# Six small edits to a fused attention and feed-forward block: paired transfers, PSUM evictions moved to ScalarE, row tails ordered ahead of transposes

## The diff under test

1. Stage 1a loads two tiles with one transfer and stores two with one transfer, at the odd tile.
2. In the qkv product every second PSUM eviction goes to ACT.
3. In the preparation of V every second eviction goes to ACT.
4. In `transp4a` the one eviction goes to ACT.
5. In `transp4b` the evictions of groups 1 and 3 go to ACT; all four write the resource `gqT{p}`.
6. In the loops of 4a and 4b the tail of tile t is listed before the transposes of tile t+1.

```diff
     def emit_ldx(t):
         p = t % 8
-        s.dma("sp", xin[:, p, :], x_all[t * 128:(t + 1) * 128, :],
-              writes=[f"R_xin{p}"], name=f"ldx{t}")
-
-    for t in range(8):
+        s.dma("sp", xin[:, p:p + 2, :],
+              x_all[t * 128:(t + 2) * 128, :].rearrange(
+                  "(a p) c -> p a c", p=128),
+              writes=[f"R_xin{p}", f"R_xin{p + 1}"], name=f"ldx{t}")
+
+    for t in range(0, 8, 2):
         emit_ldx(t)
...
-        s.dma("pool", lnx_scr[t * 128:(t + 1) * 128, :], lnx[:, p, :],
-              reads=[f"lnx{p}"], writes=[f"lnxs.{t}"], name=f"spl{t}")
-        if t + 8 < NT:
-            emit_ldx(t + 8)
+        if t % 2 == 1:
+            s.dma("pool", lnx_scr[(t - 1) * 128:(t + 1) * 128, :].rearrange(
+                "(a p) c -> p a c", p=128), lnx[:, p - 1:p + 1, :],
+                reads=[f"lnx{p - 1}", f"lnx{p}"],
+                writes=[f"lnxs.{t - 1}", f"lnxs.{t}"], name=f"spl{t}")
+        if t % 2 == 1 and t + 7 < NT:
+            emit_ldx(t + 7)
...
+                eng_e = "dve" if dj % 2 == 0 else "act"
...
+                    s.add("act", (lambda q, djl=djl, bi=bi, sp_=sp_: q.copy(
+                        stg[:, sp_, djl, :], bank(bi))),
+                        reads=[PB[bi]], writes=[f"stg{sp_}"],
+                        name=f"eqkv{st}_{dj}")
...
+            if sk % 2 == 0:
...
+            else:
+                s.add("act", (lambda q, sp_=sp_, sk=sk, tb=tb: q.copy(
+                    Vtm[:, sp_ * 8 + sk, :], bank_bf(tb))),
+                    reads=[PB[tb]], writes=["Vtm"], name=f"evV{sp_}_{sk}")
...
-        s.add("dve", (lambda q, p=p: q.tensor_copy(
+        s.add("act", (lambda q, p=p: q.copy(
             kqT[:, p, :, :], bank_bf(6).rearrange("x (a b) -> x a b",
                                                   a=8, b=128))),
             reads=[PB[6]], writes=[f"kqT{p}"], name=f"ekq{t}")
...
         mm4a(t)
+        tail4a(t)
         if t + 1 < NTO:
             transp4a(t + 1)
-        tail4a(t)
...
-            s.add("dve", (lambda q, g4=g4, tb=tb, p=p: q.tensor_copy(
-                gqT[:, p, g4 * 8:(g4 + 1) * 8, :].rearrange(
-                    "x a b -> x (a b)"),
-                bank_bf(tb))),
-                reads=[PB[tb]], writes=[f"gqT{p}"], name=f"egq{t}_{g4}")
+            if g4 % 2 == 0:
+                s.add("dve", (lambda q, g4=g4, tb=tb, p=p: q.tensor_copy(
+                    gqT[:, p, g4 * 8:(g4 + 1) * 8, :].rearrange(
+                        "x a b -> x (a b)"),
+                    bank_bf(tb))),
+                    reads=[PB[tb]], writes=[f"gqT{p}"], name=f"egq{t}_{g4}")
+            else:
+                s.add("act", (lambda q, g4=g4, tb=tb, p=p: q.copy(
+                    gqT[:, p, g4 * 8:(g4 + 1) * 8, :].rearrange(
+                        "x a b -> x (a b)"),
+                    bank_bf(tb))),
+                    reads=[PB[tb]], writes=[f"gqT{p}"], name=f"egq{t}_{g4}")
...
         mm4b(t)
+        tail4b(t)
         if t + 1 < NTO:
             transp4b(t + 1)
-        tail4b(t)
```

More of the change, by code:

```diff
@@ L701, in _build @@
                               reads=["dummy1k"], writes=["dbgdummy"], name="dbgl2")
-                s.add("dve", (lambda q, djl=djl, bi=bi, sp_=sp_: q.tensor_copy(
-                    stg[:, sp_, djl, :], bank(bi))),
-                    reads=[PB[bi]], writes=[f"stg{sp_}"], name=f"eqkv{st}_{dj}")
+                eng_e = "dve" if dj % 2 == 0 else "act"
+                if eng_e == "dve":
+                    s.add("dve", (lambda q, djl=djl, bi=bi, sp_=sp_:
+                                  q.tensor_copy(
+                        stg[:, sp_, djl, :], bank(bi))),
[3 more added lines that the diff above has]
+                    s.add("act", (lambda q, djl=djl, bi=bi, sp_=sp_: q.copy(
+                        stg[:, sp_, djl, :], bank(bi))),
+                        reads=[PB[bi]], writes=[f"stg{sp_}"],
+                        name=f"eqkv{st}_{dj}")
             if dbg and st == 0 and g == 0:
@@ L793, in _build @@
                     name=f"trV{sp_}_{sk}_{cj}")
-            s.add("dve", (lambda q, sp_=sp_, sk=sk, tb=tb: q.tensor_copy(
-                Vtm[:, sp_ * 8 + sk, :], bank_bf(tb))),
-                reads=[PB[tb]], writes=["Vtm"], name=f"evV{sp_}_{sk}")
+            if sk % 2 == 0:
+                s.add("dve", (lambda q, sp_=sp_, sk=sk, tb=tb: q.tensor_copy(
+                    Vtm[:, sp_ * 8 + sk, :], bank_bf(tb))),
+                    reads=[PB[tb]], writes=["Vtm"], name=f"evV{sp_}_{sk}")
+            else:
+                s.add("act", (lambda q, sp_=sp_, sk=sk, tb=tb: q.copy(
+                    Vtm[:, sp_ * 8 + sk, :], bank_bf(tb))),
+                    reads=[PB[tb]], writes=["Vtm"], name=f"evV{sp_}_{sk}")
     s.barrier("bar_P3")
```

## The program it belongs to

```python
x = L0_attn_x                                  # (8, 4096, 1024) f32
# attention half
h  = layernorm(x)
xa = h @ (W_attn + lora_A @ lora_B).T          # (8, 4096, 3072)
xa = (xa - xa.mean((0, 1))) * rsqrt(xa.var((0, 1)) + 1e-5) * gamma + beta
q, k, v = split(xa)                            # one head of width 1024
y  = softmax(causal(q @ k.T / sqrt(1024))) @ v
y  = (y @ W_proj.T) @ (W_proj + pA @ pB).T
x  = x + layernorm(y)
# feed-forward half: ternary weights, activations rounded to 8-bit steps by row
g  = silu(bitlinear(layernorm(x), w_gate))     # 1024 -> 4096
u  = bitlinear(layernorm(x), w_up)
x  = x + layernorm(bitlinear(g * u, w_down))   # 4096 -> 1024
```

## The kernel as it stood

| | |
|---|---|
| median of 2 runs | 6751.36 us |
| the profiled execution, its own time | 6705.85 us |
| its span, slowest core | 6704.3 us |
| busy shares | PE 62%, DVE 40%, ACT 13%, POOL 11% |
| chain of waits, by engine | PE 48%, DVE 19%, issue 11%, DMA 10%, POOL 9%, ACT 2% |
| stage 1a | about 245 to 1310 us, a tile in 4.1 us |
| `lnx<-xin` reduction on DVE, L471 | 256 of 1211 ns |
| square of 128x1024 on ACT, L473 | 256 of 1057 ns |
| stage 4b | the last 600 us or so, a tile in 18.2 and 19.9 us where it was looked at |

### Its profile

The page is one execution under the profiler, slowest core; times in us unless marked ns, Lnnn a source line. Parts: engine busy times, 40 slices in busy tenths (PEclk is TensorE's granted clock), DMA queues, the critical chain, the costliest instruction groups (busy, mean ns, idle before and its releaser), DMA issues.

```text
span 6704.3 us, 62920 instructions; the slowest of 8 cores (6674.8 to 6704.3 us)
## 1 busy us (share of the span) xinstructions
PE 4158.8 (62%) x18760; PEld 1780.3 (27%) x19100; DVE 2674.3 (40%) x3728; ACT 855.0 (13%) x1490; POOL 737.9 (11%) x2436
## 2 busy tenths in 40 slices
PE   5455555699899214555566562111777777757888
PEld 2111111222344112222222221111333333324444
DVE  2444444400444223333332323444555555564333
ACT  0122222100000000111111110211111111100000
POOL 0244444300000000000000000000000000000000
PEclk9988888899899657888888886555888888878998
DMA  3766666566022221000000003443111111123322
GB/s 125 226 192 191 189 191 189 173 176 176 30 85 82 94 55 43 32 32 24 24 24 24 24 15 121 127 139 130 38 38 38 38 39 46 39 98 109 117 106 96
DMA packets 227896, 626.48 MB, mean 93 GB/s; under 512 B 56376, under 2 KB 81000, under 8 KB 215208
## 3 DMA queue, kind: packets, MB, share of 16 engines
q1 hardware_dynamic: 207080, 555.32, 26.8%
q0 software_dynamic: 20480, 67.13, 2.5%
HBM read 450.39 MB, written 171.97 MB: 93 GB/s over the span
## 4 chain that ended last, share of the span: by engine, by line
PE 48%; DVE 19%; issue 11%; DMA 10%; POOL 9%; ACT 2%; DVEq 1%; POOLq 1%; SPq 0%; another core or an unknown queue 0%; ACTq 0%
PE pall L1214 7%; PE pall L1322 7%; PE pall L1207 5%; PE pall L680 5%; PE pall L532 4%; PE pall L930 4%; DVE lnx L491 3%; PE pall L827 2%; PE pall L845 2%; POOL lnx_scr L58 2%; POOL smalls L488 2%; PE pall L950 2%; PE pall L538 2%; PE pall L968 2%; DMA vbn<-xa_scr 1%
## 5 line engine op out<-in xcount | busy, mean ns | idle before, releaser
L508 PE MATMUL pall<-lnx 128*128 128x512 bf16 x2007 | 608.4, 454 | 459.7 <-DVE lnx L491 456.3
L1214 PE MATMUL pall<-WuT,kqT 128*128 128x512 bf16 x2017 | 562.7, 426 | 150.3 <-DVE gu L1226 148.6
L1207 PE MATMUL pall<-WgT,kqT 128*128 128x512 bf16 x1993 | 512.8, 400 | 120.9 <-ACT sg L1221 50.5
L1322 PE MATMUL pall<-WdT,gqT 128*128 128x512 bf16 x1990 | 476.3, 399 | 41.2 <-DVE gqT L1312 37.7
L508 PEld LDWEIGHTS pall<-lnx 128*128 128x128 bf16 x2048 | 205.0, 108 | 862.8 <-issue 730.6
L491 DVE TENSOR_SCALAR lnx<-xin,smalls 128x1024 bf16<-128x1024 f32 x256 | 207.9, 812 | 564.1 <-POOL smalls L488 564.1
L827 PE MATMUL pall<-Kfm,qfm 128*128 128x512 bf16 (+3 forms) x471 | 163.0, 522 | 374.7 <-DVE smalls L896 305.5
L473 ACT ACTIVATE dummy1k<-xin 128x1024 f32<-128x1024 f32 x256 | 270.6, 1057 | 738.5 <-DMA xin<-x_all 738.2
L680 PE MATMUL pall<-lnfm,WqkvT 128*128 128x512 bf16 x1504 | 343.8, 390 | 10.2 <-DVE lnfm L662 8.9
L1214 PEld LDWEIGHTS pall<-WuT,kqT 128*128 128x128 bf16 x2048 | 217.4, 107 | 458.1 <-issue 269.1
L471 DVE TENSOR_REDUCE smalls<-xin 128x1 f32<-128x1024 f32 x256 | 310.0, 1211 | 5.1 <-DMA xin<-x_all 5.1
(11 more groups left out here) (216 smaller groups left out, 4856.1 us busy)
## 6 DMA issues: line engine op xcount, KB each, us to landing
xin<-x_all SPq DMA_DIRECT2D x256, 512.0 KB, 4.1
lnx_scr<-lnx POOLq DMA_DIRECT2D x256, 256.0 KB, 4.3
lnb<-lnx_scr SPq DMA_DIRECT2D x256, 256.0 KB, 2.7
wstg<-w_gate SPq DMA_DIRECT2D x64, 512.0 KB, 4.0
wstg<-w_up SPq DMA_DIRECT2D x64, 512.0 KB, 4.1
gq_scr<-gq SPq DMA_DIRECT2D x32, 1024.0 KB, 4.8
gq<-gq_scr SPq DMA_DIRECT2D x32, 1024.0 KB, 6.3
xa_scr<-stg SPq DMA_DIRECT2D x48, 512.0 KB, 2.9
```

The lines of the kernel that those rows point to most:

```text
L508: s.add("pe", (lambda q, p=p, i=i, h=h, bi=bi, t=t: q.matmul(bank(bi), lnx[:, p, i * 128:(i + 1) * 128], lnx[:, p, h * 512:(h + 1) * 512], ...
L1207: s.add("pe", (lambda q, blk=blk, cj=cj, gb=gb, p=p: q.matmul(bank(gb), kqT[:, p, cj, :], WgT[:, cj, blk * 512:(blk + 1) * 512], start=(cj ...
L1214: s.add("pe", (lambda q, blk=blk, cj=cj, ub=ub, p=p: q.matmul(bank(ub), kqT[:, p, cj, :], WuT[:, cj, blk * 512:(blk + 1) * 512], start=(cj ...
L1322: s.add("pe", (lambda q, ds=ds, ic=ic, p=p: q.matmul(bank(ds), gqT[:, p, ic, :], WdT[:, ic, ds * 512:(ds + 1) * 512], start=(ic == 0), sto ...
```

## Timing with the edit

Change in run time: +4.2%.

The change made the kernel slower: the ratio of its time to the time before is 1.0424, with a 95% interval of 1.0377 to 1.0471. (The ratio counts the run of 7045.04 us too, and so lies a little over 6961 / 6692 = 1.040.)

What follows compares the result with a forecast made beforehand. The prediction took TensorE to be the bound in stage 4b, the only stage that moves the time much. From 6700 us, 195 + 25 - 20 + 10 + 8 = +218 gave 6918 us, with 6835 to 6990 for 8 in 10.

Steps and rivals of the forecast that it cites:

- the mechanism: Stage 4b: with the tail listed first, DVE works it off before the first eviction while TensorE idles; 195 us over 31 boundaries.
- the clock: Start of stage 4b's matmuls: the longer gap should let the granted clock fall more often, estimated at 25 us.
- The wait: Stage 4b boundaries: 5.5 us for the tail before the first eviction plus 0.8 us for ACT's evictions, 31 times, 195 us.
- Order across two engines: Stage 4b: ACT's evictions don't run beside DVE's, because all four write one resource and keep order; 0.8 us a boundary.
- Stage 4a: Stage 4a: the eviction no longer stands behind DVE's work, gaining 32 x 0.6 = 20 us.
- both engines gain about its 0.68 us: Stage 4a: moving the eviction from behind DVE's work gains both engines about its 0.68 us; 20 us back in all.
- Stage 1a: Stage 1a: fewer store issues bring nothing; if a two-tile issue is longer, odd tiles lose a little, 10 us.
- The evictions of V: Preparation of V: it loses some 8 us.
- The strongest way to the other side: Stage 1a paced by transfers and GpSimd issues; pairing saves 1 us a tile, 256 us, giving about 6650 us.

## Afterwards

### Why the prediction was right, and where its terms were off

The main cause of the slower kernel is the order of stage 4b: with the tail of a tile listed before the next tile's transposes, DVE works the tail off before it empties the first PSUM bank, and TensorE stands idle for it in each of 31 boundaries. With that reordering alone, put into the kernel before, stage 4b took 829.5 us instead of 594.5 us and the kernel 6921.08 us; with it alone taken out of the changed kernel, 4b took 648.3 us instead of 860.0 us and the kernel 6741.92 us. The undisturbed times of before and after are about 6692 and 6961 us. The forecast was 218 us of loss, and 269 us came: the mechanism was right, and most of the 51 us between them is one term, the clock.

- **The wait, forecast 195 us: right.** The forecast was 5.5 us a boundary for the tail and 0.8 us for the evictions on ACT. Measured, the first eviction starts 5.62 us later than before (6.28 - 0.66). The rest of the way took 4.00 us where TensorE ran at full speed, against 3.42 us before, so the split costs 0.58 us and not 0.8; in the changed kernel it is 4.25 us, because the transposes run at the half clock there (16 in 2.17 us). 31 x (5.62 + 0.58) is 192 us. The stage times agree: with the gap filled with matmuls so that the clock stayed at its full level, 4b took 770.4 us; before, at 594.5 us, a clock of 0.97 means about 36 us at the half level, worth up to 18 us, so about 577 us without it; the difference is 193 us.
- **The clock, forecast 25 us: mis-sized, it cost about 72 us.** This term was worked out from no row. It foresaw that the clock would fall more often, but not that each fall would be three times as long: 3.4 us in 10 boundaries before, 10.2 us in 31 after, of which some 5.5 us lay on matmuls. In time that is 860.0 - 770.4 = 90 us, against up to 18 us before. (The 72 us is thus what is left of the 265.5 us of stage 4b beside the 193 us. Counted apart from that, 356 of the 2048 matmuls of the stage start 0.43 us and not 0.22 us after the one before, against 67 before the change; 289 x 0.21 us is 61 us, and the slower transposes add 31 x 0.25 = 8 us.) The Trainium skill, "TensorE: Matmul & The Clock Gate", section "Why this matters for your kernels", advises against idle gaps of TensorE between bursts of matmuls; the traces agree that the longer gap brings the low level, with a mean granted clock of 0.97 in the stage before and 0.82 after.
- **No single piece of idle time explains the clock.** With 24 extra matmuls in each gap the longest idle piece left was 1.41 us (3.1 us in three pieces, with 16 transposes between them), and the clock fell all the same in 29 boundaries or more on seven cores, and in 17 on the eighth; with 35, placed among the transposes too, it never fell on five cores. The Trainium skill, on the same page, "TensorE: Matmul & The Clock Gate", says in Part 4, on PE-mode transposes, that they don't count as busy for the clock gate in the way matmuls do. The rows are in keeping with that, but they don't show it: a stretch of 4.3 us with 16 transposes in it mostly brought the low level, and one with 7 matmuls among the same transposes, and 4 more ahead of them, did not. The two differ in idle time as well as in what TensorE did, and the transposes weren't tried without idle time around them.
- **Order across two engines: right in kind.** The forecast put the cost of the split down to one shared resource name and to ACT's slower copy (forecast 1.06 us, measured 1.01, against 0.68 on DVE). With a name for each group the kernel took 6939 us, 20 us less, so the first share is real. It is about half: with the tail listed first, the way from the first eviction to the matmuls was 3.65 us with all four evictions on DVE, 4.25 us with the split and one name, and 3.94 us with the split and a name for each group. (The profile of the changed kernel names the transposes as the last releaser of ACT's second eviction, which hides that they themselves were held back by the eviction before.) The split alone, with the order of stage 4b put back, still lost about 50 us (6742 against 6692): 18 us of wait, and the rest because the clock now fell in all 31 boundaries and not in 10.
- **Stage 4a, forecast a gain of 20 us: it was 3.6 us (3 to 6 us over the eight cores).** The step "both engines gain about its 0.68 us" took the length of an operation for its worth. TensorE restarts 0.76 us sooner (1.86 against 2.62 us), but what sets the pace is DVE's two long passes, the store, the next load and the layernorm; that ring gained 0.39 us, and a tile's period only 0.05 us (40.96 to 40.91, one tile of each). This is read from the rows; no run tested it.
- **Stage 1a, forecast 10 us: 12.4 us.** The issue of a two-tile store is 0.81 us instead of 0.63 us, and outlasts the reduction; 0.12 us on every second tile (4.22 against 4.10 us) is 15 us by this count. Half the issues bought nothing, since the issue had been hidden.
- **The qkv product** became 7.2 us shorter, which wasn't forecast; no experiment was made on it. The evictions of V cost 2.5 us, forecast 8.

The strongest way to the other side, that stage 1a was paced by transfers and issues, didn't come about: its tiles took 4.1 us before, and 4.1 and 4.22 us after.

### What to carry to other kernels

Before moving a block of work ahead of another in a program with in-order engines, list what each engine then has in front of the operation that releases the bottleneck: DVE's tail had been free under the matmuls, and cost 5.6 us a tile as soon as it stood before the eviction that TensorE waits for. Price such a wait twice, once as idle time and once as the matmuls at the half clock that follow it; here the second was over a third of the first. And don't expect a split of evictions between two engines to pay by itself: here the way to the next matmuls was 3.65 us with all four on DVE, 4.25 us with the split and one shared resource name, and still 3.94 us with a name for each group. An order in which the slower engine's copy isn't the last one was not tried.

### What the runs showed of the hardware

- Filling idle time with matmuls that nobody reads, 35 of 0.22 us a boundary, kept the granted clock at 2.4 GHz throughout stage 4b on five cores and took it from 860 to 770 us. One run of the kernel took 6879 us instead of 6961. In the other run, of 6963.52 us, two cores were granted 0.81 of full speed, a level between 1.2 and 2.4 GHz, for 637 us of the stage, and the gain was gone: they took 855 us for it. That the added matmuls brought this on is not shown, since a core of the kernel before had 0.81 for 152 us without them.
- Doing so only in part (24 a boundary) gained next to nothing: 4b took 857.5 us against 860.0, and the low level moved from the gap and the matmuls mostly onto the matmuls. One core of the eight, with the same program, kept the full level in 14 of 31 boundaries and took 812 us.
- Where the way from the first eviction to the next matmuls was 4.00 us instead of 3.42, with the same 32 transposes at a boundary, the clock fell in 31 boundaries instead of 10.
- The issue of a GpSimd store of two tiles (512 KB) takes 0.81 us, of one (256 KB) 0.63 us.
